# Weight splits of a mixture-of-experts layer in pieces, and other orders of issue in it and in a delta rule

## What was changed

In the mixture layers the high and low split of a group's weights, before one instruction for all 4 pairs, is made one pair at a time in four consecutive units, and TensorE waits for the pair of its unit alone. The turnings of tokens behind the first 1024 and of the routing weights use bank 5, and only the logits keep bank 4. The five orders of the opening are others. In the delta rule the orders of four engines are others; the items are the same, some now taken in halves. `IRING` is 3, as the constant before.

```diff
@@ -1080,17 +1080,17 @@
...
     ORDER = {engine: [item.split() for item in order.replace("\n", " ").split("|")] for engine, order in dict(
-        tensor="""c ks.0|p q|i D.0|c ks.1|i D.1|c qs.0|i KK|p k|p v0|p v1|c qs.1|i E|c dl|i P0|c o.0|i T0|c o.1|i P1|
-            p sum|i T1|c s.0|i P2|c s.1|i T2|p z0|i P3|p kt|i T3|c gt.0|i P4|c gt.1|i T4|c out.0|i P5|i TR0|
-            c out.1|i T5|p z1|i TR1|i F|p kc|i N.0|p vt0|i N.1|p vt1""",
-        vector="""c ks.0|p qc.1|p qc.2|c ks.1|i KK.0|c qs.0|i KK.1|p qc.3|i B|p kc_.1|p kc_.2|c qs.1|i S|i V0|p kc_.3|
-            p qg|c dl|i P0|p kg|i V1|c o.0|i P1|p v0c.1|p v0c.2|c o.1|i V2|p v0c.3|i P2|c s.0|p sum|c s.1|
-            c ga.0|i V3|i P3|c ga.1|i V4|i P4|p v0g|p v1c|i P5|p z0|c out.0|p kt|p v1g|c out.1|i F.0|p z1|i F.1""",
-        scalar="""p q|p q0|p W1|i D|p k|p k0|p qt|p kt_|p sqq|p v0|p v00|i T0|p sqk|p v1|c osq.0|i T1|c osq.1|i T2|
-            p W0|p v10|i T3|p v0t|c gt.0|i T4|c gt.1|p z0|i TR0|p v1t|i T5|p z1|i TR1|p kc|p vt0|i N.0|p vt1|
-            i N.1""",
-        gpsimd="""i D0|p q|p k|p W1|p v0|c ss.0|i EB|p v1|i BH|c ss.1|c d2|i BL.0|c oz.0|c ro.0|c oz.1|i BL.1|c ro.1|
-            p W0|i PT|p sum""").items()}
+        tensor="""c ks.0|p q|c ks.1|i D.0|i KK.0|c qs.0|i D.1|p k|i KK.1|p v0|c qs.1|p v1|i E|c dl|i P0|c o.0|i T0|
+            c o.1|i P1|p sum|i T1|c s.0|i P2|p z0|i T2|c s.1|i P3|p kt|i T3|c gt.0|i P4|c gt.1|i T4|c out.0|
+            i TR0|i P5|c out.1|i T5|p z1|i F.0|p kc|i F.1|p vt0|i TR1|p vt1|i N""",
+        vector="""c ks|p qc.1|i KK.0|p qc.2|p qc.3|i B.0|c qs.0|i KK.1|i B.1|p kc_.1|p kc_.2|c qs.1|i S|p kc_.3|p qg|
+            c dl.0|i V0|i P0|c dl.1|p kg|c o|i V1|i P1|p v0c.1|p v0c.2|i V2|p v0c.3|p sum|i P2|c s.0|c ga.0|
+            i P3|i V3|c s.1|c ga.1|i P4|i V4|p v1c.1|p v0g|p v1c.2|p v1c.3|i P5|p kt|p z0|c out.0|p v1g|c out.1|
+            i F.0|p z1|i F.1""",
+        scalar="""p q|p W1|p q0|i D|p k|p qt|p k0|p kt_|p sqq|p v0|p v00|i T0|p sqk|p v1|c osq.0|i T1|c osq.1|p W0|
+            i T2|p v10|i T3|p v0t|c gt.0|i T4|p z0|c gt.1|i TR0|p v1t|i T5|p z1|p kc|i TR1|p vt0|p vt1|i N""",
+        gpsimd="""p q|i D0|p W1|i EB.0|p k|c ss.0|i EB.1|i BH.0|p v0|i BH.1|p v1|c ss.1|c d2.0|c oz.0|c d2.1|c ro.0|
+            c oz.1|i BL.0|c ro.1|i BL.1|p W0|i PT.0|p sum|i PT.1""").items()}
@@ -1194,17 +1194,20 @@
...
         bank = [ctx.enter_context(nc.psum_tensor(f"{tag}bank{i}", [P, 512], F32)) for i in range(8)]
-        spare = bank[4]
+        spare, turnb = bank[4], bank[5]
...
         LAG = 2
+        IRING = LAG + 1
...
         ends = {u.n: u for u in units if u.last}
+        split_at = {first_of[g - 1] + (9 if g == 1 else LAG + 1) + p: (g, p) for g in range(1, GROUPS) for p in range(GPAIRS)}
+        cols_of = lambda p: slice(p * P, (p + 1) * P)
@@ -1223,21 +1226,22 @@
...
-                     g_hi=2, g_lo=2, g_mm=1, u_mm=1, th=1, a1=1, a2=1, a3=1, ih=1, il=1, dn=1, added=2)
+                     g_hi=2 * GPAIRS, g_lo=2 * GPAIRS, g_mm=1, u_mm=1, th=1, a1=1, a2=1, a3=1, ih=1, il=1, dn=1, added=2)
...
 
-        PE_ORDER = """T0 T1 L0 T2 T3 B0 U0 L1 B1 U1 W0 U2 T4 T5 L2 U3 B2 W1 U4 U5 T6 T7 L3 B3 U6 U7 W2 U8 U9 U10 U11 W3"""
-        VECTOR_ORDER = """s0 s1 x0 l0 l1 x1 c0 l2 l3 s2 d0 U0 x2 c1 U1 d1 U2 l4 l5 U3 s3 c2 U4 x3 d2 U5 l6 l7 U6 c3 U7 d3"""
-        SCALAR_ORDER = """hs h0 h1 t0 h2 h3 hg e0 t1 U0 U1 w0 e1 U2 h4 h5 t2 U3 w1 U4 e2 U5 h6 h7 t3 U6 U7 w2 e3 U8 U9 U10 U11 w3"""
-        POOL_ORDER = """r0 ls r1 lg r2 U0 U1 U2 r3"""
+        PE_ORDER = """T0 T1 T2 L0 B0 T3 U0 L1 W0 B1 U1 T4 T5 U2 W1 L2 U3 T6 U4 T7 U5 B2 L3 U6 B3 W2 U7 U8 U9 W3"""
+        VECTOR_ORDER = """s0 x0 s1 l0 x1 l1 s2 c0 l2 l3 U0 d0 s3 c1 x2 l4 U1 l5 d1 U2 x3 U3 l6 U4 U5 l7 c2 d2 U6 c3 U7 d3"""
+        SCALAR_ORDER = """h0 h1 g0 hs g1 t0 e0 h2 h3 U0 t1 g2 w0 g3 h4 U1 e1 h5 U2 U3 w1 h6 t2 U4 h7 U5 e2 t3 U6 e3 U7 U8 U9
+            w2 U10 w3"""
+        POOL_ORDER = """r0 r1 ls g0 r2 r3 U0 g1 g2 U1 U2 g3"""
@@ -1250,25 +1254,27 @@
...
 
-        SYNC_ORDER = """t0 g1 t1 U0 U1 w0 U2 t2 U3 U4 U5 w1 t3 U6 U7 U8 U9 U10 U11 w2 U12 U13 U14 U15 w3"""
+        SYNC_ORDER = """t0 U0 t1 U1 w0 U2 U3 U4 t2 U5 U6 g1 w1 U7 U8 U9 w2 U10 t3 U11 w3"""
...
 
-        SPARE = [w for w in PE_ORDER.split() if w[0] in "LBW" or w in ("T4", "T5", "T6", "T7")]
+        SPARE = [w for w in PE_ORDER.split() if w[0] in "LB"]
+        TURNB = [w for w in PE_ORDER.split() if w[0] == "W" or w in ("T4", "T5", "T6", "T7")]
...
 
-            at = SPARE.index(item)
+            line = SPARE if item in SPARE else TURNB
+            at = line.index(item)
             if at:
-                kind, k = SPARE[at - 1][0], int(SPARE[at - 1][1:])
+                kind, k = line[at - 1][0], int(line[at - 1][1:])
...
 
-        turn_bank = lambda g: spare if g >= 4 else bank[6 + g % 2]
+        turn_bank = lambda g: turnb if g >= 4 else bank[6 + g % 2]
@@ -1360,7 +1366,7 @@
...
                     for j in range(TT):
-                        m = nc.tensor.transpose(spare[0:EXPERTS, j * P:(j + 1) * P], ex[:, j, :], core.ident)
+                        m = nc.tensor.transpose(turnb[0:EXPERTS, j * P:(j + 1) * P], ex[:, j, :], core.ident)
@@ -1370,7 +1376,7 @@
...
                     else:
-                        M["g_lo"].wait(pe, u.group, 1)
+                        M["g_lo"].wait(pe, u.group, 2 * u.pair + 1)
@@ -1386,11 +1392,11 @@
...
                     else:
-                        M["g_lo"].wait(pe, u.group, 2)
+                        M["g_lo"].wait(pe, u.group, 2 * u.pair + 2)
...
@@ -1425,23 +1431,24 @@
...
 
-                def split_group(g):
+                def split_pair(g, p):
...
                     if g >= 2:
-                        M["dn"].wait(act, last_of[g - 2])
-                    nc.scalar.activation(guh[:, g % 2], gur[:, :, :, :], ACT.Copy).then_inc(M["g_hi"].handle, 1)
-                    nc.scalar.activation(dph[:, g % 2], dpr[:, :, :], ACT.Copy).then_inc(M["g_hi"].handle, 1)
+                        M["dn"].wait(act, last_of[g - 2] - (GPAIRS - 1 - p))
+                    nc.scalar.activation(guh[:, g % 2, :, :, cols_of(p)], gur[:, :, :, cols_of(p)], ACT.Copy
+                                         ).then_inc(M["g_hi"].handle, 1)
+                    nc.scalar.activation(dph[:, g % 2, p, :], dpr[:, p, :], ACT.Copy).then_inc(M["g_hi"].handle, 1)
...
@@ -1465,13 +1472,12 @@
...
                             act.wait_ge(wt_held[int(k) - 2], 16)
-                        nc.scalar.activation(wt[0:EXPERTS, int(k) % 2, :], spare[0:EXPERTS, :], ACT.Copy, scale=0.5
+                        nc.scalar.activation(wt[0:EXPERTS, int(k) % 2, :], turnb[0:EXPERTS, :], ACT.Copy, scale=0.5
...
                         u = units[int(k)]
-                        for g in range(1, GROUPS):
-                            if u.n == first_of[g - 1] + (10 if g == 1 else LAG + 1):
-                                split_group(g)
+                        if u.n in split_at:
+                            split_pair(*split_at[u.n])
@@ -1487,9 +1493,10 @@
...
 
-                def split_group(g):
-                    lo(gul[:, g % 2], gur[:, :, :, :], guh[:, g % 2], "g_hi", g, 1)
-                    lo(dpl[:, g % 2], dpr[:, :, :], dph[:, g % 2], "g_hi", g, 2)
+                def split_pair(g, p):
+                    lo(gul[:, g % 2, :, :, cols_of(p)], gur[:, :, :, cols_of(p)], guh[:, g % 2, :, :, cols_of(p)],
+                       "g_hi", g, 2 * p + 1)
+                    lo(dpl[:, g % 2, p, :], dpr[:, p, :], dph[:, g % 2, p, :], "g_hi", g, 2 * p + 2)
@@ -1502,20 +1509,19 @@
...
                                                 ).then_inc(M["rstd"].handle, 1)
-                    elif kind == "l" and k == "s":
+                    elif kind == "l":
...
                         lo(dwl[:, :], dw[:, :], dwh[:, :], "small_hi", 0, 3)
-                    elif kind == "l":
-                        split_group(0)
+                    elif kind == "g":
+                        split_pair(0, int(k))
...
                         u = units[int(k)]
-                        for g in range(1, GROUPS):
-                            if u.n == first_of[g - 1] + (10 if g == 1 else LAG + 1):
-                                split_group(g)
+                        if u.n in split_at:
+                            split_pair(*split_at[u.n])
```

More of the change, by code:

```diff
@@ L1225, in ffn @@
         th, a1, a2, a3 = (sb(n, [P, 2, TB]) for n in ("th", "a1", "a2", "a3"))
-        ih, il = sb("ih", [P, 3, TB], F32R), sb("il", [P, 3, TB], F32R)
+        ih, il = sb("ih", [P, IRING, TB], F32R), sb("il", [P, IRING, TB], F32R)
         LINKS = 2 * TT + 6
@@ L1392, in down @@
                     hi, lo = (dwh[:, :], dwl[:, :]) if shared else (dph[:, u.group % 2, u.pair, :], dpl[:, u.group % 2, u.pair, :])
-                    g = u.n % 3
+                    g = u.n % IRING
                     for j in range(TT):
@@ L1426, in split_small @@
                         nc.scalar.activation(hi, raw, ACT.Copy).then_inc(M["small_hi"].handle, 1)
```

(30 more changed lines are left out.)

## What the kernel has to compute

```python
# delta rule, per token of each head (after a convolution of 4 taps, silu and l2 norms of q and k)
state = state * jnp.exp(gt)[..., None, None]
pred  = jnp.einsum('bhk,bhkv->bhv', kt, state)
delta = (vt - pred) * bt[..., None]
state = state + kt[..., None] * delta[..., None, :]
out   = jnp.einsum('bhk,bhkv->bhv', qt, state)
...
# mixture of experts: 64 experts of 64 features, the 8 best of each token
logits = x @ gate_w.T
topv, topi = jax.lax.top_k(logits, TOP_K)
W = zeros.at[arange(N)[:, None], topi].set(softmax(topv))
gate, up = split(jnp.einsum('nh,eih->nei', x, gu_w))
inter_w = silu(gate) * up * W[:, :, None]
out = jnp.einsum('nei,ehi->nh', inter_w, dp_w) + sigmoid(x @ sh_gate1_w.T) * shared(x)
```

## Baseline

| what | us |
|---|---|
| time before, median of 3 runs | 4666.87 |
| the profiled execution's own time | 4675.18 |
| its span | 4673.5 |
| TensorE busy, whole span | 4148.2 (89%) |
| VectorE busy | 3319.4 (71%) |
| GpSimd busy | 2393.6 (51%) |
| ScalarE busy | 1940.2 (42%) |
| TensorE busy in 3940 to 4060 us (opening of the second mixture layer) | 83.07 of 120 |
| TensorE busy in 4400 to 4674 us (steady units) | 257.19 of 274 |

### Its profile

How to read it: one execution, slowest core, us unless ns; L and a number is a source line. 1 busy time by engine, 2 the same in 40 slices (tenths; PEclk the granted TensorE clock), 3 DMA queues, 4 the chain that set the end, 5 groups by cost and what they waited for, 6 DMA issues and landing times. The chain is left out here.

```text
span 4673.5 us, 115874 instructions
## 1 busy us (share of the span) xinstructions
PE 4148.2 (89%) x45686; PEld 3356.3 (72%) x45686; DVE 3319.4 (71%) x5289; ACT 1940.2 (42%) x4141; POOL 2393.6 (51%) x2355
## 2 busy tenths in 40 slices
PE   4899899999999999999999997799996788699999
PEld 3777777777777777777777776588885444478887
DVE  3788888888888888888888886555554555455565
ACT  2445555555555555555555453222221333222232
POOL 1566666666666666666666665243433111233442
PEclk9899999999999999999999998899997798799999
DMA  1000000000000000000000000222210000122221
GB/s 43 2 11 11 2 11 11 2 11 11 2 11 11 2 11 11 4 9 11 11 2 11 2 2 19 66 86 88 86 61 32 1 1 1 47 77 88 87 74 62
DMA packets 61302, 127.70 MB, mean 27 GB/s; under 512 B 12376, under 2 KB 17368, under 8 KB 58592
## 3 DMA queue, kind: packets, MB, share of 16 engines
q1 hardware_dynamic: 60768, 120.29, 8.2%
HBM read 117.09 MB, written 3.16 MB: 26 GB/s over the span
## 5 line engine op out<-in xcount | busy, mean ns | idle before, releaser
L837 DVE SCALAR_TENSOR_TENSOR d_cv<-d_raw,d_tabk,d_cv 128x512 f32<-128x512 f32 x768 | 814.7, 1061 | 212.2 <-ACT d_cv L738 180.3
L1518 POOL TENSOR_TENSOR f_il<-f_a,f_ih 128x512 fp32r<-128x512 f32 x264 | 341.4, 1295 | 787.2 <-ACT f_ih L1438 787.2
L1477 ACT ACTIVATE f_th<-f_bank 128x512 f32<-128x512 f32 x264 | 157.8, 598 | 807.6 <-PE f_bank L228 807.5
L1560 DVE SCALAR_TENSOR_TENSOR f_a<-f_th,f_bank 128x512 f32<-128x512 f32 x264 | 181.6, 688 | 403.0 <-ACT f_th L1477 403.0
L228 PE MATMUL f_bank<-f_xh,f_guh 128*128 128x512 f32 x1024 | 414.3, 405 | 0.0
L228 PE MATMUL f_bank<-f_xl,f_guh 128*128 128x512 f32 x1024 | 410.8, 401 | 0.0
L228 PE MATMUL f_bank<-f_xh,f_gul 128*128 128x512 f32 x1024 | 408.9, 399 | 0.0
L1399 PE MATMUL f_bank<-f_dph,f_ih 128*128 128x256 f32 x1024 | 292.3, 285 | 29.5 <-POOL f_il L1518 29.5
L1053 POOL TENSOR_TENSOR d_st<-d_st,d_tabk 128x512 f32<-128x512 f32 x96 | 121.4, 1265 | 374.2 <-issue 360.2
L747 ACT ACTIVATE d_th<-d_cv 128x512 f32<-128x512 f32 x256 | 159.4, 623 | 363.0 <-DVE d_cv L837 362.9
L1399 PE MATMUL f_bank<-f_dph,f_il 128*128 128x256 f32 x1024 | 292.9, 286 | 0.0
(11 more groups left out here) (300 smaller groups left out, 12350.5 us busy)
## 6 DMA issues: line engine op xcount, KB each, us to landing
f_wb<-f_held SPq DMA_DIRECT2D x512, 128.0 KB, 3.0
f_gur<-in_gu SPq DMA_DIRECT2D x16, 1024.0 KB, 6.0
a_wr<-in_w SPq DMA_DIRECT2D x16, 768.0 KB, 4.2
f_dpr<-in_dp SPq DMA_DIRECT2D x16, 512.0 KB, 7.1
a_wor<-in_wout SPq DMA_DIRECT2D x16, 256.0 KB, 4.5
x<-in_x SPq DMA_DIRECT2D x1, 2048.0 KB, 8.3
f_wb<-f_held SPq DMA_DIRECT2D x8, 256.0 KB, 3.8
out_x<-x SPq DMA_DIRECT2D x1, 2048.0 KB, 7.5
```

Of the source, the lines that this page charges most:

```text
L837: m = nc.vector.scalar_tensor_tensor(y, raw[:, blk, :, j:j + P], tap(s.par, blk, j), y, ALU.mult, ALU.add)
L1477: nc.scalar.activation(th[:, u.n % 2, :], bank[u.n % 2][:, :], ACT.Tanh, scale=0.5).then_inc(M["th"].handle, 1)
L1518: nc.gpsimd.tensor_tensor(il[:, u.n % 3, :], a3[:, u.n % 2, :], ih[:, u.n % 3, :].bitcast(F32), ALU.subtract).then_inc(M["il"].handle, 1)
L1560: nc.vector.scalar_tensor_tensor(a1[:, two, :], th[:, two, :], 1.0, bank[two][:, :], ALU.add, ALU.mult).then_inc(M["a1"].handle, 1)
```

## Expected

TensorE was taken to set the pace, with no work removed and only waits moved. From 4667 us, 28 for the splits, 14 for the openings and 45 for the delta rule came off, giving 4580 us, range 4500 to 4655 us.

## Timing with the edit

The edit saved 2.7% of the run time.

The changed kernel takes 4541.1 us (median of 4 runs, 4535.8 to 4555.9) against 4669.2 us for the kernel before in the same comparison: ratio 0.973, 95% interval 0.9696 to 0.9764, 128 us less. The profiled executions differ by a little more, 4673.5 and 4534.1 us of span.

What follows compares the result with a forecast made beforehand.

Steps and rivals of the forecast that it cites:

- the opening, put at -14 us: Mixture layers' opening: a separate bank for late turnings and more work beside the routing win back 7 us per layer.
- Splits in pieces, put at -28 us: Feed-forward steady part: splitting one pair at a time lets `il` arrive on time, removing TensorE's waits, -28 us.
- Delta rule, put at -45 us: Delta rule: earlier `bh` removes about 55 us of TensorE's wait over 64 steps, 10 us return elsewhere, -45 us.
- the second half of `d2` behind `oz`: Delta rule: `d2`'s second half after `oz`'s first, where TensorE already waits 42.4 us for `d`; 10 us return elsewhere.
- The strongest way to the other side: Delta rule: later N and TR1 delay the next step's start by 1 us in 64 steps; about 4700 us; slower 0.09.

## Looking back

### Why the prediction was right in its direction and off in its terms

The forecast was 4580 us (range 4500 to 4655); 4541.1 us was measured, 128 us less than before instead of 87. The direction held. The sizes did not, and that the time fell into the range is in part luck: the gain of the delta rule was put 16 us too high, those of the opening and of the splits 55 and 9 us too low. The forecast counted waits alone; 87.9 of the 139.4 us between the two traces are shorter busy time of TensorE for the same 45686 matmuls.

- **Main cause.** Half of the gain, 69.0 of 139.4 us by the two traces, is the opening of the two mixture layers, 308.9 us before and 239.9 us after, and most of it comes from the new orders: with the orders of before put back alone the openings took 295.1 us and the kernel 4587.8 us, 47 us more. The splits in pieces are nearly as much: with whole splits put back alone the kernel took 4585.5 us, 44 us more.
- **The step that failed most: the opening, put at -14 us.** The prediction read one wait, 9.0 us for the bank that logits and routing weights shared, and gave part of it back in each layer. For that part the size came out: beside the old orders, the bank of its own and the pieces together made the openings 13.8 us shorter. What it put at almost nothing were the new orders, which took off another 55.2 us. In the first opening TensorE stood 41.9 us, behind seven different things, of which the bank held 13.1 us, and the granted clock was 0.83. After the change it stood 18.7 us, and busy time fell by 12.1 us, the clock rising to 0.91. With the new orders the bank matters little: with everything on one bank again the kernel took 4546.6 us, 5.5 us more and within the spread of the runs, and the openings 8.1 us more. The trace of the kernel before had shown the size of the opening, TensorE busy 114.5 of 154.1 us at a granted clock of 0.83 in the second layer. Of the 120 us from 3940 to 4060 us, which the table of the profile before gives as this opening, 75.7 us are the end of the attention. Which item of the new orders brings most was not tried.
- **Splits in pieces, put at -28 us: right in mechanism, too small.** The steady part, from the 21st unit on, lost 36.6 us. The forecast counted TensorE's waits for the late low part `il`, and this part held 21.2 us of them (3.3 us more lay in each opening). The rest is busy time, at a granted clock of 0.98 before and 1.00 and 0.99 after, which the sum left out. GpSimd's load was understated as well: a pair takes 1741 + 734 ns, 2.5 us, instead of 2.0 us, which with the `il` makes 3.8 us of a unit's 4.2 us. It was still on time.
- **Delta rule, put at -45 us: the wait was read rightly, the sum was not.** Over all 64 steps the wait of item E for `bh` (the rounded matrix that GpSimd makes for the inversion) fell by 43.4 us (117.2 to 73.8 us), where about 55 us were forecast. But TensorE's other waits grew by 59.0 us where 10 us were forecast, so that it stood 15.6 us longer in all. The stretch became 28.7 us shorter only because its busy time fell by 43.7 us, at a granted clock of 0.96 instead of 0.93, a term that the forecast did not have. With all four lists of before put back alone the kernel took 4557.3 us, 16 us more. With only the first part of each step new (first half of KK early, B and BH in halves) it took 4523.9 us, 17 us less than the change as made; with only the later part new, 4586.8 us. The forecast feared the second half of `d2` behind `oz`; the wait for `d` did not grow (50.1 to 36.7 us). What came new are waits for `up` (turned by VectorE inside the inversion), 40.7 us, for `zg` (the output's gate, VectorE) at the turning of v, 22.9 us, and for `ut` (ScalarE's copy of the turned inverse), 12.5 us.
- **The strongest way to the other side**, 4700 us if N and TR1, now later in the step, cost 1 us in each of 64 steps, was partly real. The later part costs 12.0 us over 64 steps beside the new first part and 31.9 us beside the old one, 0.2 to 0.5 us a step. Of its new waits 12.5 us are N's, for the copy behind TR1; the larger ones lie in the middle of the step.
- **Attention**, untouched, was 5.1 us shorter, all of it busy time at a granted clock of 0.81 instead of 0.79. With whole splits it was 460.1 us and in the five other variants 453.4 to 455.4 us. Why the splits ahead of it change its clock is open.

### What to carry to other kernels

Where TensorE waits many times in a short stretch, cost the stretch and not its longest wait: busy share and granted clock of the opening (114.5 of 154.1 us, 0.83) told more than the one wait of 9.0 us, and shorter waits paid again in faster matmuls, 12.1 us beside 23.2 us. Cut the stretch at an instruction of its own: the round numbers 3940 to 4060 us took in more of the attention than of the opening. And add up all waits of a stretch: the delta rule's largest wait shrank by 43.4 us while the sum of all grew by 15.6 us. A block of work on a helper engine, ahead of a result that TensorE needs every period, belongs in pieces that fit the idle time of one period: 7.9 us in one stretch cost 36.6 us in the steady parts, over 12 switches with a wait of up to 1.8 us each; 2.5 us in each of four units brought no wait. Lists of order that were changed together should be timed part by part: here the first part alone was better than the whole, by 17 us in the medians and 12.0 us in the traces.

### What the hardware showed beyond what was expected

Waits too short to look dangerous can cost clock: in the kernel before, six waits of at most 1.8 us in the first steady part took 10.6 us, and that part was 19.8 us longer than without them, the granted clock 0.98 instead of 1.00. Behind one of these waits the clock was 0.66 over 5 us in which TensorE was busy throughout.

More waiting does not always cost clock. In the delta rule the later part of the new lists, put behind the old first part, raised TensorE's waits from 232 us in 204 pieces to 289 us in 428 pieces, and yet its busy time fell from 2538.7 to 2515.0 us and the granted clock rose from 0.94 to 0.95. What the clock follows here is open.

A quarter of a split is not a quarter of its time. Whole, the low part of `gu` took 4.61 us on GpSimd in the first opening and 5.07 us on average in the steady part; a piece takes 1.27 us at its shortest in the opening and 1.74 us in a steady unit. In the changed kernel's timeline such a piece (L1493) starts while VectorE makes `a3` (L1579), which reads two operands from SBUF:

```profile
3019.69 0.69 DVE L1571 TENSOR_TENSOR f_a<-f_a,f_bank 128x512 f32<-128x512 f32 x1
3020.47 0.85 DVE L1579 TENSOR_TENSOR f_a<-f_a,f_wb 128x512 f32<-128x512 f32 x1
3020.72 1.74 POOL L1493 TENSOR_TENSOR f_gul<-f_gur,f_guh 128x512 fp32r<-128x512 f32 x1
3022.42 0.73 POOL L1493 TENSOR_TENSOR f_dpl<-f_dpr,f_dph 128x256 fp32r<-128x256 f32 x1
```

Every piece in the first layer's steady part took 1.74 to 1.75 us, which is 0.47 us more, where the whole split paid 0.46 us once; the `dpl` piece behind it meets none and keeps 0.73 us. VectorE can be the one that pays: in the kernel before, an `a3` that started while a whole split was running took 1.66 us instead of 0.86 us. The Trainium skill, page "GPSIMD Engine Reference", section "1. Specifications", says that GpSimd shares its access to SBUF with VectorE and that they contend where VectorE's instruction has two SBUF inputs. The trace agrees, with 0.47 us on GpSimd and 0.80 us on VectorE as the sizes. That the overlap is the cause is read from the timeline; no run moved the piece away from `a3`.
